# Reordering one slot of a fused graph-and-slice layer: h first, the search split around x2, mask and packing last

## The diff under test

ScalarE copies h before the exponentials of the previous tile. VectorE does two of the four search rounds before x2 and two behind it, and its second group of mixing steps moves behind x2 as well. ScalarE's keeping of turned weights, its mask and the next batch's normalisation move behind the normalisation of x2, and TensorE's packing moves behind the logits. The four products of the mixing matrix are made in two banks in one go, where the fourth waited before for ScalarE to empty one; VectorE then copies the third and fourth together. VectorE also has a drain at the head of the slot.

```diff
@@ VectorE
-            def top32(*jobs):
-                for r in range(TOP // 8):
+            def top32(rounds, *jobs):
+                for r in rounds:
...
+            HALVES = (range(0, TOP // 16), range(TOP // 16, TOP // 8))
...
+                    v.drain()
                     v.wait_ge(rows_gathered[s], 16 * S * (p + 1))
...
                     if exists(n + 4):
-                        top32(by_segment, by_column)
+                        top32(HALVES[0], by_segment, by_column)
                     elif exists(n + 3):
-                        top32(by_column)
-                    if mixing:
-                        mix_steps(b, i, s, 1)
+                        top32(HALVES[0], by_column)
                     if exists(n - 1):
                         slice_weights(n - 1)
...
                     v.bn_aggr(mv2[:, :], stats2[:, :]).then_inc(ln2_var_ready, 1)
                     if exists(n + 4):
+                        top32(HALVES[1], by_segment, by_column)
+                    elif exists(n + 3):
+                        top32(HALVES[1], by_column)
+                    if mixing:
+                        mix_steps(b, i, s, 1)
+                    if exists(n + 4):
                         unpack_segments()
...
             def keep_mix(done):
                 v.wait_ge(mix_psum, done)
-                v.tensor_copy(mix[:, 2, :], bank[6][:, 0:C])
-                v.wait_ge(mix3_psum, done)
-                v.tensor_copy(mix[:, 3, :], bank[2][:, 0:C]).then_inc(mix_ready, 1)
+                v.tensor_copy(mix[:, 2:4, :], bank[6][:, :].rearrange("p (m c) -> p m c", m=2)).then_inc(mix_ready, 1)
@@ ScalarE
+                    act.wait_ge(h_psum, n + 1)
+                    nc.scalar.activation(h_t[:, :, :], bank[3][:, :].rearrange("p (m c) -> p m c", m=4), ACT.Copy
+                                         ).then_inc(h_ready, 1)
                     if mixing:
                         mix_steps(b, i, s, 0)
                     if exists(n - 1):
                         exponentials(n - 1)
-                    act.wait_ge(h_psum, n + 1)
-                    nc.scalar.activation(h_t[:, :, :], bank[3][:, :].rearrange("p (m c) -> p m c", m=4), ACT.Copy
-                                         ).then_inc(h_ready, 1)
-                    if exists(n + 5):
-                        make_mask(n + 5)
-                    for slot, q in to_normalise(p, s, prepare):
-                        normalise1(2 * q + slot, slot, q)
                     if mixing:
                         mix_steps(b, i, s, 1)
-                    if exists(n - 1):
-                        keep_turned(n - 1, 1 - s, p - 1 + s)
                     act.wait_ge(ln2_var_ready, n + 1)
                     normalise(xn2[:, s, :], x2[:, s, :], mv2, rstd2, xn2_ready)
                     act.wait_ge(xn2t_psum, n + 1)
                     nc.scalar.activation(xn2_t[:, :, :], bank[4][:, C:2 * C].rearrange("p (m c) -> p m c", m=2),
                                          ACT.Copy).then_inc(xn2t_ready, 1)
+                    if exists(n - 1):
+                        keep_turned(n - 1, 1 - s, p - 1 + s)
+                    if exists(n + 5):
+                        make_mask(n + 5)
+                    for slot, q in to_normalise(p, s, prepare):
+                        normalise1(2 * q + slot, slot, q)
...
             def keep_mix(done):
                 act.wait_ge(mix_psum, done)
                 nc.scalar.activation(mix[:, 0:2, :], bank[2][:, :].rearrange("p (m c) -> p m c", m=2), ACT.Copy
-                                     ).then_inc(mix_half, 1)
+                                     ).then_inc(mix_ready, 1)
@@ TensorE
-                pe.wait_ge(mix_ready, mixes)
+                pe.wait_ge(mix_ready, 2 * mixes)
...
-                    if finish:
-                        pe.wait_ge(out_ready, ending[-1][0] + 3)
-                    if exists(n + 5):
-                        pack_bits(n + 5)
-                    else:
-                        pe.wait_ge(keys_ready, TOTAL)
                     if mixing:
                         mix_steps(b, i, s, 1)
...
                     mm(bank[5][:, :], ones[0:1, :], blog, start=False, stop=True).then_inc(logits_psum, 1)
+                    if finish:
+                        pe.wait_ge(out_ready, ending[-1][0] + 3)
+                    if exists(n + 5):
+                        pack_bits(n + 5)
+                    else:
+                        pe.wait_ge(keys_ready, TOTAL)
...
-                for m in range(3):
-                    dst = bank[2][:, m * C:(m + 1) * C] if m < 2 else bank[6][:, 0:C]
+                for m in range(4):
+                    dst = bank[2 if m < 2 else 6][:, m % 2 * C:(m % 2 + 1) * C]
                     mm(dst, ot_pair[:, m, :], w_out[:, m, :], start=True, stop=False)
                     last = mm(dst, ones[64:65, :], bout, start=False, stop=True)
                 last.then_inc(mix_psum, 1)
...
-            def end_mix(done):
-
-                pe.wait_ge(mix_half, done)
-                mm(bank[2][:, 0:C], ot_pair[:, 3, :], w_out[:, 3, :], start=True, stop=False)
-                mm(bank[2][:, 0:C], ones[64:65, :], bout, start=False, stop=True).then_inc(mix3_psum, 1)
```

More of the change, by code:

```diff
@@ L262, in adj_ffn @@
         xs_copied = sem("xs_copied")
-        mix3_psum = sem("mix3_psum")
-        mix_half = sem("mix_half")
         v3_ready = sem("v3_ready")
@@ L668, in _ @@
                 make_keys(m)
-                top32(by_segment)
+                top32(range(TOP // 8), by_segment)
                 unpack_segments()
                 if m < 3:
-                    top32(by_column)
+                    top32(range(TOP // 8), by_column)
                 if m < 2:
@@ L1320, in make_mix @@
                 last.then_inc(mix_psum, 1)
-            def end_mix(done):
-                pe.wait_ge(mix_half, done)
-                mm(bank[2][:, 0:C], ot_pair[:, 3, :], w_out[:, 3, :], start=True, stop=False)
-                mm(bank[2][:, 0:C], ones[64:65, :], bout, start=False, stop=True).then_inc(mix3_psum, 1)
             steps = {(0, 2): (close_sums,), (1, 1): (slice_tokens,), (2, 0): (turn_tokens,), (2, 1): (project_xbc,),
                      (3, 0): (project_gate,), (4, 1): (convolve,), (5, 1): (spread,), (6, 0): (correlate,),
-                     (6, 2): (outputs,), (7, 1): (turn_outputs,), (8, 0): (project_out,), (9, 0): (make_mix,),
-                     (9, 2): (end_mix,)}
+                     (6, 2): (outputs,), (7, 1): (turn_outputs,), (8, 0): (project_out,), (9, 0): (make_mix,)}
             def mix_steps(b, i, s, point):
@@ L1341, in _ @@
                     step(B)
-            pe.wait_ge(mix_ready, B)
+            pe.wait_ge(mix_ready, 2 * B)
             pe.wait_ge(swt_kept, TOTAL + 2)
```

## The computation

```python
# graph part: for each row the first 25 neighbours, their maximum, one projection
xn = layernorm(x)
idx = first 25 columns with adj != 0
agg = xn[idx].max(over the 25)          # with max(agg, 0) where there are at most 25
x2 = x + relu(concat([xn, agg]) @ W + b)
# slice part: 8 heads of 64 slices
xn2 = layernorm(x2)
sw = softmax((xn2 @ W_x.T + b_x) @ W_slice.T + b_slice, scaled by temperature)
st = (sw.T @ (xn2 @ W_fx.T + b_fx)) / sum(sw)       # 64 tokens for each batch
ot = hydra(st)                                      # projections, convolution, scan both ways, gate
out = x2 + (sw @ ot) @ out_w.T + out_b
```

## Where the time went without the edit

| | |
|---|---|
| median of 3 runs | 4211.85 us (4210.73 to 4213.67) |
| profiled execution, its own time | 4216.93 us |
| its span | 4215.1 us |
| GpSimd busy | 3067.3 us (73%) |
| VectorE busy | 2956.0 us (70%) |
| TensorE matmul busy | 2585.8 us (61%) |
| ScalarE busy | 1840.6 us (44%) |

### Its profile

The page is one execution under the profiler, slowest core; times in us unless marked ns, Lnnn a source line. Parts: engine busy times, 40 slices in busy tenths (PEclk is TensorE's granted clock), DMA queues, the critical chain, the costliest instruction groups (busy, mean ns, idle before and its releaser), DMA issues.

```text
span 4215.1 us, 39511 instructions
## 1 busy us (share of the span) xinstructions
PE 2585.8 (61%) x7632; PEld 1443.0 (34%) x7632; DVE 2956.0 (70%) x5410; ACT 1840.6 (44%) x5388; POOL 3067.3 (73%) x3252
## 2 busy tenths in 40 slices
PE   2454446665667656675566666666656666566667
PEld 1222223333334333343233333343333433334335
DVE  6666668766678667777677677777667877678642
ACT  3454544444444444454444454444534445334220
POOL 6777777777777777777777777777777777777740
PEclk7666667666677777677776766777667776767777
DMA  7555555555556565555555555555655555555541
GB/s 236 176 163 177 165 164 173 161 177 192 174 176 194 183 198 177 175 188 192 175 190 182 175 184 193 176 184 190 200 174 177 175 190 186 186 163 174 181 128 69
DMA packets 342597, 747.15 MB, mean 177 GB/s; under 512 B 73179, under 2 KB 189407, under 8 KB 325984
## 3 DMA queue, kind: packets, MB, share of 16 engines
q0 software_dynamic: 153600, 419.64, 33.2%
q1 hardware_dynamic: 170336, 291.51, 19.8%
q10 hardware_dynamic: 18432, 33.56, 2.1%
HBM read 660.53 MB, written 83.89 MB: 177 GB/s over the span
## 4 chain that ended last, share of the span: by engine, by line
POOL 35%; issue 14%; PE 13%; DVE 12%; ACT 10%; DMA 7%; DVEq 5%; ACTq 2%; SPq 2%; POOLq 0%
POOL sb_gathered L564 35%; DVE sb_agg L737 8%; DMA sb_sw_cur<-turned_weights 4%; ACT sb_mask L958 4%; DVEq L739 4%; ACT sb_expo L967 3%; PE bank L1119 2%; DMA sb_gathered<-normed_table,sb_indices 2%; PE bank L1263 1%; ACT sb_mask L961 1%; ACTq L938 1%; PE bank L1129 1%; ACTq L960 1%; PE bank L1190 1%; PE bank L1247 1%
## 5 line engine op out<-in xcount | busy, mean ns | idle before, releaser
L564 POOL DMA_INDIRECT sb_gathered<-normed_table,sb_indices x3200 | 3055.4, 955 | 993.9 <-issue 989.1
L737 DVE TENSOR_REDUCE sb_agg<-sb_gathered 128x256 f32<-128x6400 f32 x128 | 1401.7, 10950 | 6.7 <-DMA sb_gathered<-normed_table,sb_indices 6.7
L967 ACT ACTIVATE sb_expo<-bank,sb_head_neg 128x64 f32<-128x64 f32 x1024 | 305.4, 324 | 1502.4 <-DVE sb_head_neg L713 1502.1
L1190 PE MATMUL bank<-sb_gnn_w,sb_h_t 128*128 128x256 f32 x1024 | 464.8, 633 | 523.5 <-ACT sb_h_t L1005 523.5
L1190 PEld LDWEIGHTS bank<-sb_gnn_w,sb_h_t 128*128 128x128 f32 x1024 | 315.2, 323 | 632.6 <-ACT sb_h_t L1005 566.5
L958 ACT ACTIVATE sb_mask<-sb_adj_t 128x2048 bf16<-128x2048 int32 x128 | 509.3, 3979 | 35.8 <-DMA sb_adj_t<-in_adj 35.8
L1119 PE MATMUL bank<-sb_mix,sb_sw_cur 128*128 128x256 f32 x896 | 322.3, 523 | 49.3 <-DMA sb_sw_cur<-turned_weights 25.8
L1210 PE MATMUL bank<-sb_wlog,sb_xn_t 128*128 128x512 f32 x512 | 308.8, 734 | 60.6 <-ACT sb_xn_t L1018 60.6
L1129 PE MATMUL bank<-sb_mask,sb_pack 128*128 128x256 bf16 x1024 | 196.8, 357 | 221.7 <-ACT sb_mask L961 199.9
L1139 PE MATMUL bank<-sb_sw,sb_xn 128*128 128x512 f32 x512 | 322.8, 765 | 0.0
L1185 PE MATMUL bank<-sb_ident,sb_agg_f 128*128 128x128 f32 x256 | 72.6, 378 | 365.3 <-DVE sb_agg_f L740 365.3
(11 more groups left out here) (205 smaller groups left out, 3814.0 us busy)
## 6 DMA issues: line engine op xcount, KB each, us to landing
sb_adj_t<-in_adj SPq DMA_DIRECT2D x128, 1024.0 KB, 7.4
sb_gathered<-normed_table,sb_indices POOLq DMA_INDIRECT x3200
turned_weights<-sb_swt_out ACTq DMA_DIRECT2D x128, 256.0 KB, 4.6
sb_sw_cur<-turned_weights SPq DMA_DIRECT2D x112, 256.0 KB
sb_x_t<-in_x SPq DMA_DIRECT2D x128, 128.0 KB
sb_xn_t<-normed_table SPq DMA_DIRECT2D x128, 128.0 KB, 7.8
x_rows<-sb_x SPq DMA_DIRECT2D x128, 128.0 KB, 2.7
sb_ln_x<-in_x SPq DMA_DIRECT2D x112, 128.0 KB
```

The lines of the kernel that those rows point to most:

```text
L564: pool.indirect_dma_start(out=gathered[:, s, k * C:(k + 1) * C], out_offset=None, in_=tables[own], in_offset=bass.IndirectOffsetOnAxis(ap= ...
L737: v.tensor_reduce(agg[:, :], gathered[:, s, :].rearrange("p (k c) -> p c k", k=S), AX_X, ALU.max).then_inc(gather_free, 1)
L967: last = nc.scalar.activation(expo[:, cols], bank[5][:, cols], ACT.Exp, bias=head_neg[:, h:h + 1], accum_out=head_sum[:, h:h + 1])
L1190: mm(bank[4][:, 0:C], h_t[:, k, :], wg[:, k, :], start=(k == 0), stop=False)
```

## Timing with the edit

New time over old: 1.0869, so slower.

The changed kernel takes 4579.76 us (median of 4 runs, 4570.85 to 4584.01) beside 4212.76 us before: the ratio is 1.0869, with a 95% interval of 1.085 to 1.0888. That is 367 us slower, where 4205 us was forecast.

A forecast was written before the change was run, and what follows sets the result against it. GpSimd's gathers were taken to bound the whole middle; 3.2 + 0.6 us from the tail and 0 to 5 us from the middle made 4 to 9 us saved, so 4205 us was forecast, range 4197 to 4213 us.

The forecast's parts named there:

- the gathers bound the middle, so the middle could only gain 0 to 5 us: Whole middle of the kernel: GpSimd's 3,200 gathers, one every 1.26 us, bound it, so slot changes return 0 to 5 us.
- The rival that was named, at 3 us in each of seven passes of mixing steps: Mixing slots: late normalisation delays SyncE's loads and turned weights, VectorE frees buffers late; 4229 us; slower by over 0.2%: 0.09.
- The last slot: exponentials and the keeping of turned weights leave the path, 3.2 us: Tail behind the last gather: exponentials no longer precede h's copy, nor keeping the normalisation; about 2.3 + 0.9 us saved.
- The mixing matrix made in two banks in one go: 0.6 us: Tail, last mixing matrix: a fourth product, estimated at 2.3 us spacing, now precedes one copy, so about 0.6 us goes.
- The gain as a whole, 4 us from the tail: Tail behind the last gather, where no stream hides anything: 3.2 + 0.6 us saved, of a total 4 to 9 us.

## Looking back

### Why the prediction was wrong

The main cause: the next batch's normalisation moved to the end of ScalarE's slot (a slot is the work on one tile of 128 rows), and SyncE, whose program has the store of those rows ahead of the next slot's loads, stood there until it was done. The next slot's rows and turned weights then came late: in one slot the rows were there 6.8 us after the maximum over the gathered rows was ready (2682.02 beside 2675.24 us), and TensorE took up the maximum 11.2 us late, at 2686.39 us. So slot after slot became a ring through ScalarE, SyncE, a DMA, TensorE and back to ScalarE, of 34.2 us in a plain slot (one without mixing steps), longer than the 31.3 us that 25 gathers take. With the normalisation alone put back behind the exponentials, the changed kernel took 4208.23 us in place of 4579.76. With SyncE's waits moved behind the next loads at every other slot border, and no other engine touched, it took 4232.03 us. With the normalisation alone moved late in the kernel before, that took 4561.46 us.

- **The step that failed: the gathers bound the middle, so the middle could only gain 0 to 5 us.** That the gathers bound it was right for the kernel before, where GpSimd waited 4.9 us for VectorE in 3,200 gathers. That it would stay so was wrong. The step rested on the spare time of the engines in a slot, and spare time of each engine says nothing of the time around a ring through several of them. The changed kernel's engines have as much work as before, and its batches 1 to 6 take 3404.6 us in place of 3022.2.
- **The rival that was named, at 3 us in each of seven passes of mixing steps.** Its mechanism was the normalisation ending late, SyncE's later loads standing behind it, and turned weights landing late. That is the cause in the main; but the rows, which SyncE loads just ahead of the turned weights, were waited for first, and TensorE waited 966.7 us for them and then 40.6 us for turned weights. The size was wrong by a factor of more than ten. Only the mixing slots were thought to be short of time; the loss is (3404.6 - 3022.2) / 96 = 4.0 us a slot in six batches, and in batches 2 to 6 it is 4.4 us in slots with mixing steps and 4.1 us in those without. The lag was not made up on the way: at three tiles in batches 1, 3 and 6 the maximum started 25 to 28 us after the tile's last gather ended, beside 2 to 3 us before.
- **Where it does not happen.** In batch 0 the order is the same, and the time is too (488.0 beside 487.1 us). It has neither mixing steps nor output products, and the ring does not close there: in one of its slots the rows were there at 325.85 us, and the maximum was ready only at 327.59 us. The first ten slots of batch 1, with mixing steps but without output products, already take 344.8 us in place of 320.9. In batch 7 no rows are normalised for a next batch, and its gathers take as long as before, 504.3 beside 503.8 us.
- **The last slot: exponentials and the keeping of turned weights leave the path, 3.2 us.** Held. From the floored maximum to the start of the normalisation of x2 it was 4088.21 - 4077.42 = 10.79 us and is 4452.95 - 4445.42 = 7.53 us, 3.3 us less.
- **The mixing matrix made in two banks in one go: 0.6 us.** Held. From the first of its products to the first output product it was 4181.31 - 4170.70 = 10.61 us and is 4543.40 - 4533.35 = 10.05 us.
- **The gain as a whole, 4 us from the tail.** From the last maximum to the end, the changed kernel takes 141.3 us beside 148.7 us. The two savings are 3.8 us of these 7.4. The rest lies in stretches for which nothing was forecast: 2.1 us between the start of that normalisation and the first product of the mixing matrix (82.5 and 80.4 us), a stretch that is 80.1 to 83.6 us long in the six profiles, and 1.5 us behind the first output product. With the normalisation put back, the median is 3 us under that of the kernel before, inside the noise (the interval of the ratio is 0.9986 to 1.0005). A gain of the forecast 4 us is neither shown nor ruled out by these runs.

What was not separated: how much of the 20 us left after SyncE's waits were moved belongs to the borders that were left as they were, and why that kernel's runs are spread from 4216.38 to 4249.81 us. Nor was the ring added up for slots with mixing steps, which are 2.7 us longer than the plain ones in the changed kernel.

### What to carry to other kernels

When an instruction moves later on one engine, look at which DMA queue waits for it, and at what stands behind that wait in the queue's program. Then add up the ring once around, from a load's issue through landing, use and the moved work to the next issue, and compare it with the slot: if it is longer, the slot takes the ring's length, as it did here with every engine idle for 33% of the span or more. A queue's waits belong behind the loads that the next slot needs first: moving them there at every other slot border brought back 348 of the 367 us.

### What the runs showed of the hardware that was not expected

Loads of the same size took no longer in the slower kernel: the normalised rows landed in 5.4 us in the median after issue, beside 7.8 us before, and the bytes moved are the same 747.15 MB. So the wait of TensorE, 966.7 us for these rows in the changed kernel beside 136.9 us before, is late issue and not slower transfer. The Trainium skill, in the page Trainium Kernel Development and Optimization, section Key Constraints, says that DMAs issued from SyncE, ScalarE and GpSimd run on the same 16 DMA engines, and that issuing from several at once only saves issue time. No run here issues the same transfers from another engine, so none shows this. SyncE's issue of these rows took 0.355 us in the median; what was lost was the wait ahead of it, and moving SyncE's waits behind the next loads at every other slot border took the kernel from 4579.76 to 4232.03 us.
